# Two cross-attention layers: weight sums, staging loads, bias sums and the joint in another order

### What does this kernel compute?

```python
# x, ctx: (8, 256, 512) float32. Layer 0, channel attention over the 256 tokens:
g_x     = conv1x1(g_w, g_b, ctx).T;  theta_x = conv1x1(theta_w, theta_b, x).T
phi_x   = conv1x1(phi_w, phi_b, ctx)
W       = theta_x @ phi_x / 512
x       = batch_norm(conv1x1(w_w, w_b, (W @ g_x).T)) + x

# Layer 1: two cross-attentions to the same ctx, 16 heads of 128, then an MLP of 2048
for i in (1, 2):
    h  = layer_norm(x)
    q  = h @ wq + bq;  k = ctx @ wk + bk;  v = ctx @ wv + bv
    k, v = one more row each (bias_k, bias_v)
    x  = x + softmax(q @ k.T / sqrt(128)) @ v @ wo + bo
h = layer_norm(x)
return x + gelu(h @ w_fc1 + b_fc1) @ w_fc2 + b_fc2
```

### Which lines change?

The sums of key weights become a function of their own, `sums`. From the second round of a pass on they are made right after the splits of the key weights that precede them, a round ahead; the first sums of a pass lie in staging slots, and so do the first value weights of a pass, which are loaded and split before the round's second set of key weights. The subtraction for the value bias moves behind the splits of the value weights. The bias row of a norm is added in the first pair of heads (or the first MLP body) behind the norm, each chunk after that step's output tiles, and VectorE awaits it one body later. In the openings, the second group of context blocks comes after the small products of layer 0; the first loads are put in another order, with a semaphore of their own for two weights. In the joint, the first logits and their softmax come before the last norm rows. ScalarE waits before it writes the first four staging slots of a pass until the weights and sums that lie there have been used.

```diff
 JOINT = {1: [("Z", 0, 0, 0)], 2: [("Z", 0, 0, 1), ("Z", 0, 0, 2)], 3: [("Z", 0, 0, 3)],
-         4: [("q", 0, 0, 0), ("q", 0, 0, 1)], 5: [("q", 0, 1, 0), ("q", 0, 1, 1)],
-         6: [("Z", 0, 1, 0), ("L", 0), ("Z", 0, 1, 1)], 7: [("Z", 0, 1, 2), ("Z", 0, 1, 3), ("X", 0)]}
+         4: [("q", 0, 0, 0), ("q", 0, 0, 1)], 5: [("q", 0, 1, 0), ("q", 0, 1, 1), ("L", 0), ("X", 0)],
+         6: [("Z", 0, 1, 0), ("Z", 0, 1, 1)], 7: [("Z", 0, 1, 2), ("Z", 0, 1, 3)]}
...
         out += [("M", b, 0)] + ([("pg", b + 1, 0)] if more else [])
+        out += [("th", b, 0), ("WM", b, 0)] + ([("pg", b + 1, 1)] if more else [])
         out += blocks(1) if b == 4 * p else []
-        out += [("th", b, 0), ("WM", b, 0)] + ([("pg", b + 1, 1)] if more else [])
         out += [("wy", b, 0), ("wy", b, 1)]
...
+        early_v = at(r, 8192, ("early_v0", [CH, 256], F32), ("early_v1", [CH, 256], F32))
+        early_s = at(r + 8256, 8256, ("early_s0", [4, 2, P], F32)) + at(r + 3 * 4128, 4128, ("early_s1", [4, 2, P], F32))
...
                 for i in range(2):
-                    if e == 0:
+                    if r:
+                        sp.wait_ge(split_v[i], r)
+                    if r == GROUPS:
+                        for k in range(4):
+                            sp.wait_ge(sent[k], 16 * len(KV) // 8)
+                    elif e == 1:
                         sp.wait_ge(z_x, TILES // 2 * (r // GROUPS + 1))
-                    else:
-                        sp.wait_ge(split_v[i], r)
-                    sp.dma_start(rawv[i][:], wv[2 * e + i]).then_inc(rawv_in[i], 16)
+                    sp.dma_start((rawv if e else early_v)[i][:], wv[2 * e + i]).then_inc(rawv_in[i], 16)
...
             load_chunk(0)
-            for src, dst in ((pgw, wpg), (thw, wth), (www, www_s)):
-                sp.dma_start(dst[:], src).then_inc(l0_w, 16)
+            sp.dma_start(wpg[:], pgw).then_inc(l0_w, 16)
             sp.dma_start(pgb_s[:], pgb.partition_broadcast(P)).then_inc(l0_w, 16)
+            load_chunk(1)
+            sp.dma_start(wth[:], thw).then_inc(l0_w2, 16)
+            sp.dma_start(www_s[:], www).then_inc(l0_w2, 16)
+            load_x(0)
             load_key_weights(0, 0)
-            load_chunk(1)
-            load_x(0)
+            load_x(1)
             load_key_weights(0, 1)
             bias_row(0)
+            load_x(2)
             load_chunk(2)
+            load_value_weights(0)
             load_chunk(3)
-            for b in range(1, 4):
-                load_x(b)
+            load_x(3)
...
                     if (i, o) == (0, C11):
-                        if r % GROUPS == 0:
-                            load_value_weights(r)
                         if r + 1 < ROUNDS:
...
                     if r == GROUPS - 1 and t == PAIR_TILES - 1:
+                        load_value_weights(GROUPS)
                         load_x(6)
...
-            def keys(r, i):
+            def key_blocks(i):
+                return {(1, 1): raw[i][:, 0:2, 0:P], (1, 2): raw[i][:, 2:4, 0:P],
+                        (2, 1): raw[i][:, 0:2, P:2 * P], (2, 2): raw[i][:, 2:4, P:2 * P]}
+
+            def key_sums(r, i):
+
+                early = r == 0 or (r, i) == (GROUPS, 1)
+                return [(early_s[i] if early else ks)[:, k] for k in range(4)]
+
+            def sums(r, i):
 
                 n = quad(r, i)
-                a11, a12 = raw[i][:, 0:2, 0:P], raw[i][:, 2:4, 0:P]
-                a21, a22 = raw[i][:, 0:2, P:2 * P], raw[i][:, 2:4, P:2 * P]
-                s1, s2, s3, s4 = (ks[:, k] for k in range(4))
+                a = key_blocks(i)
+                s1, s2, s3, s4 = key_sums(r, i)
                 pool.wait_ge(raw_in[i], 16 * (r + 1))
                 if n:
                     pool.wait_ge(k_form, 7 * n)
-                if r % GROUPS == 0 and i == 1:
-                    pool.wait_ge(z_x, TILES // 2 * (r // GROUPS + 1))
-                pool.tensor_tensor(s1, a21, a22, ALU.add).then_inc(s_form, 1)
-                pool.tensor_tensor(s3, a11, a21, ALU.subtract).then_inc(s_form, 1)
+                if r == 1 and i == 0:
+                    pool.wait_ge(z_x, TILES // 2)
+                elif (r, i) == (GROUPS, 1):
+                    pool.wait_ge(sent[3], 16 * len(KV) // 8)
+                elif (r, i) == (GROUPS + 1, 0):
+                    pool.wait_ge(z_x, TILES)
+                pool.tensor_tensor(s1, a[2, 1], a[2, 2], ALU.add).then_inc(s_form, 1)
+                pool.tensor_tensor(s3, a[1, 1], a[2, 1], ALU.subtract).then_inc(s_form, 1)
                 pool.wait_ge(s_form, 4 * n + 1)
-                pool.tensor_tensor(s2, s1, a11, ALU.subtract).then_inc(s_form, 1)
+                pool.tensor_tensor(s2, s1, a[1, 1], ALU.subtract).then_inc(s_form, 1)
                 pool.wait_ge(s_form, 4 * n + 3)
-                pool.tensor_tensor(s4, a12, s2, ALU.subtract).then_inc(s_form, 1)
-                sources = {P1: a11, P6: s2, P2: a12, P7: s3, P5: s1, P3: s4, P4: a22}
+                pool.tensor_tensor(s4, a[1, 2], s2, ALU.subtract).then_inc(s_form, 1)
+
+            def keys(r, i):
+
+                n = quad(r, i)
+                a = key_blocks(i)
+                s1, s2, s3, s4 = key_sums(r, i)
+                sources = {P1: a[1, 1], P6: s2, P2: a[1, 2], P7: s3, P5: s1, P3: s4, P4: a[2, 2]}
                 first = casts["done"]
                 for k in range(8):
                     if k < 7:
                         if n:
                             pool.wait_ge(unit, UNIT["K", (n - 1) // 2, (n - 1) % 2, k] + 1)
-                        if k == P3:
+                        if k == P6:
                             pool.wait_ge(s_form, 4 * n + 4)
                         pool.tensor_copy(wks[:, 0, k], sources[k]).then_inc(hi_part, 1)
...
 
                 if r:
                     pool.wait_ge(free, FREE["V", r - 1, PAIR_TILES - 1] + 1)
-                if i == 0:
-                    pool.wait_ge(vrow_in, 16 * (r + 1))
-                    pool.tensor_tensor(vb[:], raw_vb[:, :, 0, :], raw_vb[:, :, 1, :], ALU.subtract).then_inc(vb_ready, 1)
                 to = slice(i * 256, i * 256 + 256)
+                own = (rawv if r % GROUPS else early_v)[i]
                 pool.wait_ge(rawv_in[i], 16 * (r + 1))
-                pool.tensor_copy(wvs[:, 0, :, to], rawv[i][:]).then_inc(hi_part, 1)
+                pool.tensor_copy(wvs[:, 0, :, to], own[:]).then_inc(hi_part, 1)
                 casts["done"] += 1
                 pool.wait_ge(hi_part, casts["done"])
-                pool.tensor_tensor(wvs[:, 1, :, to], rawv[i][:], f(wvs[:, 0, :, to]), ALU.subtract).then_inc(split_v[i], 1)
+                pool.tensor_tensor(wvs[:, 1, :, to], own[:], f(wvs[:, 0, :, to]), ALU.subtract).then_inc(split_v[i], 1)
+
+            def value_bias(r):
+
+                if r:
+                    pool.wait_ge(free, FREE["V", r - 1, PAIR_TILES - 1] + 1)
+                pool.wait_ge(vrow_in, 16 * (r + 1))
+                pool.tensor_tensor(vb[:], raw_vb[:, :, 0, :], raw_vb[:, :, 1, :], ALU.subtract).then_inc(vb_ready, 1)
...
 
                 pool.wait_ge(brow_in, n * 16 + 16)
-                pool.wait_ge(ln_z, n * TILES + 4 * c + 4)
+                first = ("w", n * BODIES * CHUNKS + c, 3) if n < LAYERS else ("W", c, 3)
+                pool.wait_ge(free, FREE[first] + 1)
                 for t in range(4 * c, 4 * c + 4):
                     pool.tensor_tensor(x[:, t, :], x[:, t, :], brow[:], ALU.add).then_inc(ln_bias, 1)
...
+            sums(0, 0)
             keys(0, 0)
             for r in range(ROUNDS):
                 if r % GROUPS == 0:
                     for i in range(2):
                         forms_lo(r // GROUPS, i)
+                    sums(r, 1)
+                    values(r, 0)
+                    values(r, 1)
                     keys(r, 1)
-                    values(r, 0)
                 else:
                     values(r, 0)
                     keys(r, 1)
-                values(r, 1)
+                    values(r, 1)
+                value_bias(r)
                 if r + 1 < ROUNDS:
+                    sums(r + 1, 0)
                     keys(r + 1, 0)
+                if r + 1 < ROUNDS and (r + 1) % GROUPS:
+                    sums(r + 1, 1)
...
             queries(0)
             normalise(0, 1, (0, 1))
             outputs(0)
-            add_bias(0, 0)
             normalise(0, 2)
             normalise(0, 3)
-            for c in range(1, CHUNKS):
-                add_bias(0, c)
             queries(1)
             for E in range(HBODIES):
                 last = E % BODIES == BODIES - 1
@@ -715,21 +751,27 @@
                 if E:
                     queries(E + 1)
                 if last:
-                    normalise(n, 0)
-                    normalise(n, 1)
-                    add_bias(n, 0)
-                    normalise(n, 2)
+                    for c in range(3):
+                        normalise(n, c)
+                if E % BODIES == 0:
+                    for c in range(3):
```

(38 more changed lines are left out.)

### What did one profiled run look like?

One profiled execution on the slowest core, in us unless ns is written; L12 is line 12 of the kernel. 1 busy time (PEld: TensorE's weight loads), 2 busy tenths in 40 slices (PEclk: granted clock), 3 DMA queues, 4 the chain that ended last, 5 costly groups with the idle time before them and its releaser, 6 DMA issues.

```text
span 2436.9 us, 33484 instructions
## 1 busy us (share of the span) xinstructions
PE 2330.1 (96%) x12144; PEld 1965.9 (81%) x12144; DVE 1526.5 (63%) x2444; ACT 1177.4 (48%) x2897; POOL 883.4 (36%) x876
## 2 busy tenths in 40 slices
PE   7899999899999889999999998999999999999999
PEld 4777777677777678888888887888888887788887
DVE  4676777667767676666666677666666666634343
ACT  3222223322222466666666677666666667422222
POOL 3786885577868541110111155110011114711110
PEclk9999999999999989999999999999999999999999
DMA  4667677377676623333443333333333332100001
GB/s 138 231 242 271 234 247 244 122 242 248 242 271 234 213 87 129 131 128 122 139 139 113 126 112 120 118 134 129 128 127 134 131 113 70 35 26 26 27 1 69
DMA packets 147937, 352.88 MB, mean 145 GB/s; under 512 B 9536, under 2 KB 75584, under 8 KB 131392
## 3 DMA queue, kind: packets, MB, share of 16 engines
q1 hardware_dynamic: 147056, 350.65, 41.5%
q10 hardware_dynamic: 720, 0.10, 0.0%
HBM read 211.78 MB, written 138.94 MB: 144 GB/s over the span
## 4 chain that ended last, share of the span: by engine, by line
PE 79%; POOL 7%; DVE 5%; ACT 5%; issue 2%; DMA 1%; SPq 0%; DVEq 0%; POOLq 0%; ACTq 0%
PE U L739 20%; PE U L741 19%; PE U L740 19%; PE T L867 4%; PE O L739 2%; PE O L741 2%; PE S L741 2%; PE O L740 2%; PE S L739 2%; PE S L740 2%; POOL wvs L627 2%; DVE hT L1310 2%; ACT aff L1036 1%; POOL wvs L624 1%; ACT probs L1077 1%
## 5 line engine op out<-in xcount | busy, mean ns | idle before, releaser
L572 POOL CAST wos<-raw 128x1024 fp32r<-128x1024 f32 x20 | 21.2, 1059 | 952.1 <-PE U L741 952.1
L1329 DVE TENSOR_TENSOR x<-x,U 128x512 f32<-128x512 f32 x384 | 260.7, 682 | 80.0 <-PE U L741 77.6
L1069 ACT ACTIVATE probs<-S,nm 128x257 f32<-128x257 f32 x512 | 237.7, 476 | 39.8 <-DVE nm L1337 39.7
L1337 DVE TENSOR_REDUCE nm<-S 128x2 f32<-128x514 f32 x256 | 177.2, 692 | 126.5 <-PE S L741 122.5
L1087 ACT ACTIVATE PT<-T 128x512 fp32r<-128x512 f32 x256 | 152.5, 596 | 174.5 <-PE T L867 174.1
L1077 ACT ACTIVATE probs<-probs,rs 128x256 f32<-128x256 f32 x512 | 230.1, 500 | 1.1 <-DVE rs L1341 1.1
L739 PE MATMUL U<-wvs,plain 128*128 128x512 f32 x512 | 203.3, 397 | 23.2 <-issue 23.1
L1024 ACT ACTIVATE stage<-tmp 128x512 fp32r<-128x512 f32 x128 | 81.0, 633 | 278.5 <-DVE tmp L1302 278.5
L739 PE MATMUL U<-wos,oT 128*128 128x512 f32 x512 | 213.6, 417 | 0.4 <-DVE oT L1352 0.4
L1352 DVE SCALAR_TENSOR_TENSOR oT<-O,hc,oT 128x256 fp32r<-128x256 f32 x256 | 123.8, 483 | 143.7 <-ACT oT L1096 143.6
L1345 DVE TENSOR_TENSOR PT<-T,PT 128x512 fp32r<-128x512 f32 x256 | 175.3, 685 | 44.5 <-ACT PT L1087 44.5
(11 more groups left out here) (188 smaller groups left out, 6756.8 us busy)
## 6 DMA issues: line engine op xcount, KB each, us to landing
kd<-stage SPq DMA_DIRECT2D x128, 516.0 KB, 3.8
kb<-kd SPq DMA_DIRECT2D x64, 1032.0 KB, 4.8
vd<-stage SPq DMA_DIRECT2D x128, 512.0 KB, 4.2
vb<-vd SPq DMA_DIRECT2D x64, 1024.0 KB, 5.0
raw<-wk SPq DMA_DIRECT2D x32, 512.0 KB, 4.9
rawv<-wv SPq DMA_DIRECT2D x32, 512.0 KB, 5.7
raw<-wa SPq DMA_DIRECT2D x24, 512.0 KB, 5.9
raw<-wb SPq DMA_DIRECT2D x24, 512.0 KB, 5.8
```

The lines of the kernel that those rows point to most:

```text
L1069: ins = act.activation(probs[:, r, qt, 0:257], S[:, qt, 0:257], ACT.Exp, bias=nm[:, r, qt:qt + 1], scale=-1.0, accum_out=sums[:, r, qt:qt ...
L1329: dve.tensor_tensor(x[:, tile, :], x[:, tile, :], bank(what, s, t), ALU.add).then_inc(free, 1)
L1337: dve.tensor_reduce(nm[:, J % 2, :], S[:, :, 0:257], AX.X, ALU.min).then_inc(least, 1)
```

### How long did it take before?

| | |
|---|---|
| time, median of 3 runs | 2436.52 us (2435.9 to 2436.61) |
| profiled execution: its own time, its span | 2438.72 us, 2436.9 us |
| TensorE busy | 2330.1 us, 96% |
| VectorE busy | 1526.5 us, 63% |
| ScalarE busy | 1177.4 us, 48% |
| GpSimd busy | 883.4 us, 36% |
| mean granted TensorE clock | 0.989 |
| HBM traffic | 144 GB/s over the span |

### What did the forecast say?

TensorE, busy 96% of the span, was taken to bound the kernel, leaving roughly 107 us of standstill plus clock loss to recover. Terms 35 + 16 + 5 + 3 + 8 + 1 = 68 us gave 2369 us, range 2356 to 2388.

### Did it help?

Change in run time: -3.3%.

The changed kernel took 2356.6 us (2355.32 to 2359.53), the kernel before 2436.57 us; the ratio is 0.9667, with a 95% interval of 0.9647 to 0.9687. By that ratio the change takes away about 81 us, where 68 were forecast.

What follows compares the result with a forecast made beforehand.

Steps and rivals of the forecast that it cites:

- The size of the key rounds: Key rounds: TensorE's waits on GpSimd vanish, 24.6 us for key weights plus about 10.8 us before value products, 35 us.
- The reserve: Key rounds: about 4.5 us leaves GpSimd's series per round, more than both waits, so both should vanish.
- waits of VectorE for banks: Key products: VectorE is nearly full, so a few us may return as such waits, setting the range's upper side.
- The first rounds: First value weights of each pass: loading early removes 12 us of two gaps, and the 0.54 clock behind another 4.
- The openings: Openings: later second block group hides a 3.8 us wait, less loading before the first product gives about 1; 5 us.
- The joint: Joint: the 6.7 us wait for probabilities partly becomes a wait for normalised rows; gain counted as 3 us.
- The first norm: First norm: four bias sums at a time instead of twelve recover about 8 of roughly 11 us lost.
- The later norms: Norms after the first: the changed bias sums give 1 us.

### Why the prediction had the cause right and the size too small

The forecast was 2369 us, 68 us less than before, with a range of 2356 to 2388. The kernel came to 2356.6 us; by the ratio of the runs it is about 81 us less, 2355.4 us, at and just past the fast end of the range. The main cause is the one named: in the later key rounds TensorE waited for GpSimd, which split value weights, made sums and split key weights in series. With that old order put back alone the changed kernel takes 45 of its 81 us again. In the trace the key part of a round falls from 22.2 to 19.04 us. The other parts put back one at a time cost 17 us (bias sums) and 5 us (joint) and gain 3 us (openings, within the uncertainty); with the 16.5 us that the trace shows for the first rounds the sum is 80.5 of the 81 us.

**The size of the key rounds is the step that failed.** The forecast took the rows of waits at their word: 24.6 us for key weights plus 10.8 us ahead of the value products, 35 us. The change removed 46 us in the trace. This is the largest part of the 13 us by which the whole came out larger. The view counts idle time from the drawn end of a product, and products start 0.23 us apart but are drawn 0.39 us long, so each stop hides 0.16 us; the product behind a stop takes 0.31 to 0.34 us instead of 0.23. A stop shown as 1.75 us costs 2.0 us, and one shown as 0.81 us costs 1.0. Over 28 stops, two in each of 14 rounds, one of which the rows leave out, that is 7 of the missing 11 us. About 3 us more is a third stop in each round, 0.2 us with the slower starts around it, that stands in no row of products: in one round GpSimd ended a split at 122.20 us, the weight load that needed it waited 0.29 us and started at 122.25.

**The reserve was right.** The forecast said that taking 4.5 us out of the series exceeds the waits, so that both vanish. They did. Putting back the sums alone (3.35 us) costs 23 us, putting back the value bias alone (1.3 us) costs nothing measurable (5 us by its trace), and both cost 45 us. After the change the value splits end 1.63 us before the value products start:

```profile
116.05 2.40 POOL L651 TENSOR_TENSOR wvs<-rawv,wvs 128x1024 fp32r<-128x1024 f32 x1
...
120.08 0.39 PE L781 MATMUL U<-wvs,plain 128*128 128x512 f32 x1
```

So the first 1.6 us added to the series are nearly free and the rest is paid 14 times: 1.7 of the 3.35 us for the sums alone, and 1.8 us a round measured. The few us that the forecast kept for waits of VectorE for banks did not come: over the 100 us from 120 us on TensorE stands still for none, with VectorE busy for 73. Nor was VectorE nearly full before: it was busy for 15.6 of the 20 us from 120 us on.

**The first rounds were right**: two gaps of 6.2 us and the low clock behind them, 16 us forecast, 16.5 us measured (12.6 in the key parts, 3.9 in the value parts behind them). Behind a gap, where the clock was 0.54, TensorE is now busy throughout at 1.00. No run puts the late load back alone, so this part rests on the traces.

**The openings had the wrong sign.** The forecast was a gain of 5 us, because the small products of layer 0 would cover a wait of 3.8 us. They cover it and make two others. The first batch's small product now comes right behind the first group's copies and waits 2.8 us for its input, and the second group of context blocks now keeps ScalarE and VectorE busy when the first batch's output is due, which costs 3.3 us. They stand in place of waits of 3.5 us and, in three pieces, 2.5 us. In the second opening the new order makes waits of 1.2 and 0.5 us for VectorE. With the old order put back alone these are gone, the second opening is 37.36 instead of 39.07 us, and the first is the same, 50.5 for 50.7 us. The new order of loads starts the first product 1.3 us earlier (9.12 for 10.44 us), but the fourth batch's input is loaded behind the first value weights and a chunk of context, and TensorE waits 1.5 to 3.2 us for it in the profiled executions. That order of loads was not put back alone. Here the order of blocks was argued from the wait that it removes alone, without asking what the blocks' copies would then stand before.

**The joint was worth more**: 5.6 us in the trace for 3 forecast, and 5 us with the old order put back alone. The wait of 6.7 us for the probabilities came back with it, and products behind it ran at the lower clock, 0.50 over 4 us. The forecast had this wait turn in part into one for the normalised rows, and so it did, but for less than the 3.7 us that it allowed: that wait grew from 1.35 to 2.56 us, and one of 2.4 us for the low parts that VectorE makes of those rows (hT) is new. It also left out the clock.

**The first norm was worth more**: 11.4 us in the trace for 8, and the old rows of bias sums put back alone cost 17 us over all norms. The forecast counted 8 of about 11 us lost, leaving some for what four sums at a time would still hold up. Before, TensorE's stop there was this row:

```profile
PE U L810 <- DVE hT L1310: 7.4, 1, 7.4
```

In the changed kernel only one instruction beside such a row at that norm is long, 1.44 us, where one beside twelve sums took 11.13 us. VectorE's stop also costs clock: with the old rows back, behind it TensorE had a granted clock of 0.50 over 10 us and was busy for 4.13 of them. The later norms gave 5 us for 1 forecast. The change made the rows of sums shorter and moved them at once, and no run tells the two apart.

The Trainium skill, page "SBUF — State Buffer", section "Who interferes with whom", says that a VectorE instruction with two SBUF inputs contends with a GpSimd instruction that reads SBUF, and that issue order decides which of them blocks. The trace agrees in kind: the held instruction (hT from aff and hT) has two such inputs. Its length is another matter: it waited through the last eight GpSimd instructions of the row at the first norm, some 1.3 us each, but for one or less at the second (1.47 and 1.80 us). What decides between the two was not found; the held instruction starts 5.29 us into its row and the one of 1.47 us starts 5.36 us into the other.

What stays open is why the same row of twelve sums holds VectorE for 11 us at one norm and for 1 to 2 us at the other. Both are the same in the kernel before and with the bias rows put back, so it is not chance from run to run; but the instruction starts at the same moment of the row in both, so that moment may be what matters.

### What carries over to other kernels?

Price a repeated short stop from start to start of the products around it, not from the idle column: here stops shown as 1.75 and 0.81 us cost 2.0 and 1.0 us. Look at the weight loads too, since one of them showed a short stop that the products did not. When a helper engine feeds the bottleneck with a deadline, its pieces do not cost by their durations; read the slack from the trace, and count only what exceeds it. Before moving work into a gap, look at which work of the other engines stands behind the new place, since a wait can move rather than go.

### What did the runs show of the hardware?

One VectorE instruction with two SBUF inputs, 0.69 us long alone, lasted 11.13 us beside twelve GpSimd sums in a row, and 11.12 us in a kernel in which the row starts 63 us earlier; beside four sums in a row the longest at that norm took 1.44 us. TensorE's clock followed: after the stop it was granted 0.50 of full speed, the lower of its two levels (1.2 of 2.4 GHz), and stretches that had held such stops stayed at 1.00 once the stops were gone. The many short stops of the key rounds, 1.8 us and less, did not lower the clock (1.00 in 120 to 220 us of the kernel before).
